# Segment sum with layer norm: 336 sorted groups instead of 324, and both byte casts on ScalarE

### What does this kernel compute?

```python
agg = jax.ops.segment_sum(edge_attr, src, num_segments=6250)   # edge_attr: 206250 x 128 f32
node_in = jnp.concatenate([x, agg], axis=1)
out = (node_in @ W1 + b1) @ W2 + b2
x = _layernorm(x + out, axis=-1)
```

### What does the change do?

336 groups are sorted and 202 stay raw (606 tiles); part A takes 474 raw tiles; a woven group takes 1.6 raw scatters. By the kernel's formulas there are 529 blocks, ten batches of 36 groups (the tenth of 12 groups) and block 413 is the first to wait for part B. The cast of the low byte (`byte0`) moves from VectorE into ScalarE's `take_bytes`, right behind that of `byte1`, and VectorE signals `place` by a semaphore of its own.

```diff
-    Y = 324
+    Y = 336
...
-    PARTS = ((0, 492), (492, TILES))
-    PIECES = ((0, 0, 132), (0, 132, 492), (1, 492, TILES))
+    PARTS = ((0, 474), (474, TILES))
+    PIECES = ((0, 0, 132), (0, 132, 474), (1, 474, TILES))
...
-        return min((12 * slow + 17 * fast) // 10, TILES)
+        return min((12 * slow + 16 * fast) // 10, TILES)
...
-            def take_byte1(g):
+            def take_bytes(g):
...
-                nc.scalar.activation(byte1[:, g % SORTS, :, :], tile_of(g)[:, :, 0:D].bitcast(u8)[:, :, 1::4], ACT.Copy,
-                                     scale=256.0).then_inc(byte1_ready, 1)
+                bytes_in = tile_of(g)[:, :, 0:D].bitcast(u8)
+                nc.scalar.activation(byte1[:, g % SORTS, :, :], bytes_in[:, :, 1::4], ACT.Copy, scale=256.0)
+                nc.scalar.copy(byte0[:, g % SORTS, :, :], bytes_in[:, :, 0::4]).then_inc(bytes_ready, 1)
...
-            def begin_group(g):
-                if g == Y - 1:
-                    dve.wait_ge(rest_loaded, DMA)
-                else:
-                    i = load_of(g)
-                    dve.wait_ge(data_loaded[i % LSLOTS], DMA * (i // LSLOTS + 1))
+
+            def make_place(g):
                 if g >= SORTS:
                     dve.wait_ge(sorted_, g - SORTS + 1)
-
-            def take_byte0(g):
-                nc.vector.tensor_copy(byte0[:, g % SORTS, :, :], tile_of(g)[:, :, 0:D].bitcast(u8)[:, :, 0::4]
-                                      ).then_inc(byte0_ready, 1)
...
+                last.then_inc(place_ready, 1)
...
-                begin_group(g)
                 make_place(g)
-                take_byte0(g)
...
-                pe.wait_ge(byte1_ready, g + 1)
-                pe.wait_ge(byte0_ready, g + 1)
+                pe.wait_ge(bytes_ready, g + 1)
+                pe.wait_ge(place_ready, g + 1)
```

More of the change, by code:

```diff
@@ L365, in bass_segment_sum_resnorm_kernel @@
         key_ready = sem("key_ready")
-        byte0_ready = sem("byte0_ready")
-        byte1_ready = sem("byte1_ready")
+        bytes_ready = sem("bytes_ready")
+        place_ready = sem("place_ready")
         rows_cleared = sem("rows_cleared")
@@ L652, in _ @@
             act.wait_ge(rows_cleared, 1)
-            take_byte1(0)
+            take_bytes(0)
             take_ranks(0, 0, 0)
-            take_byte1(1)
+            take_bytes(1)
             count = 1
@@ L662, in _ @@
                 if g + 2 < Y:
-                    take_byte1(g + 2)
+                    take_bytes(g + 2)
                 act.wait_ge(sorted_, g + 1)
@@ L1005, in _ @@
             finish_slots(0, 0, 0)
-            def begin_group(g):
-                if g == Y - 1:
-                    dve.wait_ge(rest_loaded, DMA)
-                else:
-                    i = load_of(g)
-                    dve.wait_ge(data_loaded[i % LSLOTS], DMA * (i // LSLOTS + 1))
+            def make_place(g):
                 if g >= SORTS:
                     dve.wait_ge(sorted_, g - SORTS + 1)
-            def take_byte0(g):
-                nc.vector.tensor_copy(byte0[:, g % SORTS, :, :], tile_of(g)[:, :, 0:D].bitcast(u8)[:, :, 0::4]
-                                      ).then_inc(byte0_ready, 1)
-            def make_place(g):
                 if g % PART == 0:
@@ L1023, in make_place @@
                 for t in range(T):
-                    nc.vector.tensor_scalar(place[:, g % SORTS, t, :], slot_iota[:, :, :].rearrange("p k r -> p (k r)"),
+                    last = nc.vector.tensor_scalar(place[:, g % SORTS, t, :], slot_iota[:, :, :].rearrange("p k r -> p (k r)"),
                                             slot_f[:, g * T + t:g * T + t + 1], None, ALU.is_equal)
+                last.then_inc(place_ready, 1)
             def make_onehot(n):
```

### What did one profiled run look like?

How to read it: one execution, slowest core, us unless ns; L and a number is a source line. 1 busy time by engine, 2 the same in 40 slices (tenths; PEclk the granted TensorE clock), 3 DMA queues, 4 the chain that set the end, 5 groups by cost and what they waited for, 6 DMA issues and landing times.

```text
span 1647.6 us, 49830 instructions
## 1 busy us (share of the span) xinstructions
PE 1481.1 (90%) x16835; PEld 1350.7 (82%) x16835; DVE 1319.4 (80%) x3655; ACT 786.1 (48%) x2166; POOL 1049.7 (64%) x1014
## 2 busy tenths in 40 slices
PE   7479999889899999899999989998888999949996
PEld 3368888779799988899988889888887888839996
DVE  9879887989877878987987777776656888839887
ACT  6368787676465566566556556554440000000005
POOL 1233677877777777777777777777777777740000
PEclk9689999899999999999999999999999999979998
DMA  9774666678788888888888888888878999948882
GB/s 324 274 253 143 181 199 186 202 237 268 253 258 271 270 259 264 260 264 261 271 265 263 256 277 271 260 258 254 267 233 268 314 310 312 324 128 230 232 231 79
DMA packets 348014, 408.92 MB, mean 248 GB/s; under 512 B 30099, under 2 KB 237074, under 8 KB 347634
## 3 DMA queue, kind: packets, MB, share of 16 engines
q1 hardware_dynamic: 278182, 259.10, 53.4%
q0 software_dynamic: 48144, 133.61, 22.1%
q10 hardware_dynamic: 21436, 13.03, 2.7%
HBM read 252.47 MB, written 153.16 MB: 246 GB/s over the span
## 4 chain that ended last, share of the span: by engine, by line
POOL 39%; PE 25%; issue 16%; DMA 8%; DVE 6%; ACT 5%; POOLq 1%; DVEq 0%; SPq 0%; ACTq 0%
POOL bounce L560 28%; POOL bounce L570 11%; PE p_sort L1251 8%; DMA bounce<-rows,row_at 7%; PE p_sort L1272 3%; PE p_sort L1274 3%; PE p_sort L1270 3%; PE p_y L1251 1%; ACT arena L642 1%; ACT rows L670 1%; ACT rows L669 1%; PE p_raw L1251 1%; PE p_y L1310 1%; DVE place L1024 1%; PE p_last L1270 1%
## 5 line engine op out<-in xcount | busy, mean ns | idle before, releaser
L560 POOL DMA_INDIRECT bounce<-raw,raw_at x642 | 675.2, 1052 | 195.7 <-issue 195.1
L1274 PE MATMUL p_sort<-byte,place 128*128 128x128 bf16 x3888 | 693.6, 220 | 0.0
L1272 PE MATMUL p_sort<-byte,place 128*128 128x128 bf16 x3888 | 693.4, 220 | 0.0
L1032 DVE TENSOR_TENSOR onehot<-node_iota,blk 128x596 f32<-128x596 f32 x526 | 409.4, 778 | 199.8 <-PE p_y L1251 92.2
L1270 PE MATMUL p_sort<-data,place 128*128 128x129 bf16 x2907 | 523.3, 224 | 14.2 <-DVE byte L1017 13.0
L570 POOL DMA_INDIRECT bounce<-rows,row_at x324 | 350.5, 1082 | 150.9 <-issue 78.5
L1272 PEld LDWEIGHTS p_sort<-byte,place 128*128 128x128 bf16 x3888 | 384.4, 99 | 8.0
L1274 PEld LDWEIGHTS p_sort<-byte,place 128*128 128x128 bf16 x3888 | 378.8, 97 | 0.0
L1251 PE MATMUL p_sort<-onehot,blk 128*128 128x149 f32 x2304 | 338.4, 300 | 41.9 <-DVE onehot L1032 36.4
L1251 PEld LDWEIGHTS p_sort<-onehot,blk 128*128 128x128 f32 x2304 | 309.6, 192 | 70.8 <-DMA blk<-bounce 32.3
L1024 DVE TENSOR_SCALAR place<-slot_iota,slot_f 128x512 bf16<-128x512 f16 x972 | 307.9, 371 | 23.9 <-PE p_sort L1274 20.8
(11 more groups left out here) (218 smaller groups left out, 1340.6 us busy)
## 6 DMA issues: line engine op xcount, KB each, us to landing
blk<-bounce SPq DMA_DIRECT2D x526, 258.0 KB
data<-in_edge_attr_dram SPq DMA_DIRECT2D x161, 384.0 KB
raw<-in_edge_attr_dram SPq DMA_DIRECT2D x82, 384.0 KB
bounce<-zeros SPq DMA_DIRECT2D x5, 2064.0 KB, 19.2
bounce<-raw,raw_at POOLq DMA_INDIRECT x642
raw<-in_edge_attr_dram ACTq DMA_DIRECT2D x25, 384.0 KB
bounce<-zeros SPq DMA_DIRECT2D x22, 258.0 KB, 4.3
bounce<-zeros POOLq DMA_DIRECT2D x21, 258.0 KB, 4.6
```

What stands on the lines that cost most here:

```text
L560: pool.indirect_dma_start(out=bounce_e[:, :], out_offset=bass.IndirectOffsetOnAxis(ap=raw_at[:, n:n + 1], axis=0), in_=raw[:, n // T % RGR ...
L1032: nc.vector.tensor_tensor(onehot[:, n % 2, :, :], node_iota[:, :].unsqueeze(1).to_broadcast([P, C, W]), keys.to_broadcast([P, C, W]), ALU. ...
L1272: nc.tensor.matmul(lower(g, k), lhsT=lhsT, rhs=byte1[:, g % SORTS, t, :], start=(t == 0), stop=False)
L1274: last = nc.tensor.matmul(lower(g, k), lhsT=lhsT, rhs=byte0[:, g % SORTS, t, :], start=False, stop=(t == T - 1))
```

### What were the times without the change?

| | |
|---|---|
| median of 3 runs | 1656.57 us (1654.48 to 1658.29) |
| the profiled execution | 1649.21 us, span 1647.6 us |
| busy, of the span | PE 1481.1 us (90%), DVE 1319.4 (80%), GpSimd 1049.7 (64%), ScalarE 786.1 (48%) |
| chain that ended last | POOL 39%, PE 25%, issue 16%, DMA 8%, DVE 6%, ACT 5% |
| row scatters issued, 900 to 1100 us | 55 |
| last row scatter | between 1200 and 1250 us |

### Faster or slower?

The edit saved 1.2% of the run time.

The changed kernel takes 1630.86 us (median of 4, 1628.82 to 1634.76) against 1655.53 us for the kernel before (median of 4, 1647.71 to 1658.29): ratio 0.9878, 95% interval 0.985 to 0.9905. The times of the kernel before spread wider than those of the changed one: 25 later runs of it had a median of 1650.54 us, from 1642.08 to 1657.61.

A forecast was written before the change was run, and what follows sets the result against it. The prediction took GpSimd's scatters as the limit from about 0.2 ms on. Stall removed -23, woven part +10, fewer blocks after the sort -10, cast +4 gave -19 us, so 1637 us, range 1618 to 1653.

The forecast's parts named there:

- GpSimd is the limit of the woven groups: From about 0.2 ms on, GpSimd's indirect scatters bound the kernel; in mid-kernel it is full, at 1.333 us a scatter.
- The way to the other side: TensorE and ScalarE's longer list keep woven groups at 3.60 us: 33 us lost, 1670 us; slower overall given 0.11.
- GpSimd ends 32 us sooner: At the end of GpSimd's scatters: 942 instead of 966, 24 fewer at 1.333 us each, 32 us sooner.
- The woven part 10 us longer: Sort's woven part: from 238 groups of 2.7 scatters to 250 of 2.6, 7.4 more at 1.333 us, 10 us later.
- the 3.60 of the sum: In the kernel before, a woven group of one row scatter and 1.7 raw ones lasts about 3.60 us.
- The stall vanishes, 23 us: Before the last blocks, TensorE and VectorE's 23.4 us wait for the last raw tile should vanish: -23 us.
- The cast's move, 4 us in the early groups: Byte cast moved from VectorE to ScalarE, already 78% busy from 200 to 300 us: 4 us added for groups 10 to 60.
- The sum: Whole kernel: -23 + 10 - 10 + 4 = -19 us, so 1637 us.

### Why was the prediction right, and which terms were off?

**The main cause.** The kernel before ended when GpSimd's 966 scatters were out and the 120 blocks that wait for the last of them were summed; ahead of those blocks TensorE and VectorE stood for 23.4 us. Sorting 12 more groups and leaving 36 fewer raw tiles takes 24 scatters off GpSimd, and 1.6 raw tiles a group put the sort's end and GpSimd's end so that nobody waits. Neither half alone gives the gain: 1.6 tiles with the old 324 groups took 1652.38 us against 1650.54, the stall grown to 46.1 us; 336 groups with 1.7 tiles, both casts on ScalarE, took 1656.02 us, no stall left, but the sort 20.7 us later than with 1.6. (Some 4 to 6 us of that run's time come from the cast's move, as shown below; 336 groups with 1.7 tiles and the cast left on VectorE were not run.) Both halves together, without the cast's move, took 1624.89 us (ratio 0.9837). The forecast of 1637 us from a stall that vanishes was right in its mechanism; 1630.86 us was measured. That its sum came so close is in part luck: two terms were too small by about as much, one on each side.

**GpSimd is the limit of the woven groups: right.** From 450 to 1150 us it has no free time in either kernel: no gap ahead of a scatter is longer than 0.32 us. Its row before and the changed kernel's (POOL is the last of the busy times):

```profile
450.00:1150.00 700.00, 662.24 (x8684) 624.17 (x8684) 552.02 (x1555) 415.70 (x1110) 542.61 (x517) 0.98 0.84 264
```

```profile
450.00:1150.00 700.00, 669.53 (x8869) 631.90 (x8869) 478.44 (x1421) 504.44 (x1337) 545.13 (x509) 0.99 0.84 266
```

Busy time and 0.304 us behind each issue make 542.61 + 517 x 0.304 = 700 us before and 545.13 + 509 x 0.304 = 700 us after. The way to the other side, woven groups that TensorE and ScalarE keep at 3.60 us, fell too: with 1.7 tiles a group in the changed kernel and all else as it is, the groups went from 3.57 to 3.65 us, so 1.6 tiles did shorten them.

**GpSimd ends 32 us sooner: half of it.** Its last scatter moved from 1463.8 to 1448.4 us, 15.4 us. The step that failed priced each of the 24 scatters saved at the mean, 1.333 us, and left that mean as it was. An undisturbed scatter takes 0.96 us and the gap behind it 0.305 us, so 24 fewer are worth 30.4 us. But some issues are held for longer (last section), and this time above 0.96 us, summed over all scatters, rose from 1025.7 - 966 x 0.96 = 98 us to 1016.4 - 942 x 0.96 = 112 us, 14 us more. If it goes by groups, at 98 / 324 = 0.30 us each, 12 more groups bring 4 us of that. The other 10 us were no law of the new mix: with 1.7 tiles the same 942 scatters had 99 us above 0.96, and the last one began 26.3 us sooner than in the kernel before; with the low byte's cast left on VectorE it was 107 us, and 21.5 us sooner. Why it is most in the changed kernel stays open. It cost little at the end, because GpSimd's end was no longer the end.

**The woven part 10 us longer: 22.6 us.** 3.47 us a group were forecast, 3.57 measured; before it was 3.66 and not the 3.60 of the sum. Again the mean was scaled as a whole: with 1.265 us a scatter and 0.24 us of held time a group, 250 groups of 2.6 scatters come to 882 us, 12 us more than before. The rest, some 11 us, is held time that rose to 0.29 us a group. With the low byte's cast left on VectorE a group took 3.55 us and the woven part 887.2 us, so some 6 us of the excess came with the cast's move.

**The stall vanishes, 23 us: right, and a second wait went with it.** The part behind the last group lost 41.3 us: 23.4 us of stall, 9 blocks of 1.16 us, 10.4 us, and 5.1 us of another wait for blocks that the forecast had not seen, just behind the sort's end in the kernel before:

```profile
1249.00 0.78 DVE L1032 TENSOR_TENSOR onehot<-node_iota,blk 128x596 f32<-128x596 f32 x1 [5.10 <-DMA blk<-bounce]
```

By the kernel's formulas that is block 247, nine behind the sort's end, and the first to wait for groups 288 to 323. With 336 groups those are 12 groups further back when block 247 is loaded, and the next such wait, for the tenth batch, stands at block 283. The other 2.4 us are about what the restart behind the stall cost. Stretches of the kernel before (length, busy of PE, PEld, DVE, ACT, POOL, clock, DMA share, GB/s):

```profile
1470.00:1475.00 5.00, 4.52 (x19) 4.55 (x20) 2.93 (x7) 0.00 (x0) 0.00 (x0) 0.53 0.82 238
1475.00:1480.00 5.00, 4.99 (x37) 4.62 (x36) 4.60 (x9) 0.00 (x0) 0.00 (x0) 1.00 0.78 229
```

TensorE had stood idle for 23 us. In the 5 us after that its granted clock was 0.53, near the lower of its two levels (1.2 of 2.4 GHz), and 19 multiplies took 4.52 us; at the pace of the next stretch, with the clock at 1.00, they would have taken 2.6 us, an estimate of 2 us lost. So the two terms that were too small, 13 us in the woven part and 8 us behind it, nearly cancelled.

**The cast's move, 4 us in the early groups: about right in sum.** The kernel before with the cast moved alone took 1654.49 against 1650.54 us (ratio 1.0029); the changed kernel took 6.0 us more than with the cast left on VectorE (1630.86 against 1624.89, from different batches of runs). Where the loss lies is less sure, and not in the early groups alone: the first woven block began at 368.4, 367.9 and 369.5 us in the three kernels with both casts on ScalarE, and at 363.9, 366.4 and 367.4 in the three without. On the means that is 2.7 us, but kernels with the same early code differ by 3.5. The woven part, which the forecast left free of this cost, was 5.8 us longer with the move in the new geometry and 3.4 us in the old one (873.8 against 870.4), each from single profiled executions.

**The sum.** -19 us was forecast. The two profiled executions differ by -14.5 us (+4.5 + 22.6 - 41.3 - 0.3), the medians of their runs by -24.7, and against the 25 later runs of the kernel before it is -19.7. The profiled execution of before, 1649.21 us, lies below the median of its runs.

### What carries over to other kernels?

Where two queues end in a common tail, find which of them the tail waits for, and move work so that both arrive together: here the wait in front of the last blocks could be read off one line of the timeline, and lowering the rate alone, from 1.7 to 1.6 tiles, moved the wait (from 23.4 to 46.1 us) and not the end. Freeing an engine that isn't the limit, VectorE from 80% to 71%, gained nothing, loaded ScalarE instead (48% to 55%) and cost some 4 us. And a mean time per issue should be split into the undisturbed issue and the time for which others hold it before it is scaled to another mix.

### What was not expected of the hardware?

A scatter's issue has two lengths, and the long one mostly goes with VectorE. From the timeline of the changed kernel (GpSimd and VectorE alone):

```profile
906.55 0.96 POOL L560 DMA_INDIRECT bounce<-raw,raw_at  x1 [0.30 <-issue]
907.77 0.78 DVE L1024 TENSOR_TENSOR onehot<-node_iota,blk 128x596 f32<-128x596 f32 x1 [2.44 <-PE p_y L1241]
907.82 1.72 POOL L570 DMA_INDIRECT bounce<-rows,row_at  x1 [0.30 <-issue]
908.61 0.31 DVE L1033 TENSOR_TENSOR arena<-arena,p_y 128x149 f32 x1
908.83 0.87 DVE L1015 TENSOR_SCALAR place<-slot_iota,slot_f 128x512 bf16<-128x512 f16 x3
909.84 0.96 POOL L560 DMA_INDIRECT bounce<-raw,raw_at  x1 [0.30 <-issue]
910.88 0.78 DVE L1024 TENSOR_TENSOR onehot<-node_iota,blk 128x596 f32<-128x596 f32 x1 [1.18 <-PE p_raw L1241]
911.10 1.39 POOL L560 DMA_INDIRECT bounce<-raw,raw_at  x1 [0.30 <-issue]
911.73 0.31 DVE L1033 TENSOR_TENSOR arena<-arena,p_raw 128x149 f32 x1
911.96 0.89 DVE L1015 TENSOR_SCALAR place<-slot_iota,slot_f 128x512 bf16<-128x512 f16 x3
```

and, from the same kernel, an issue that was not held:

```profile
860.91 0.96 POOL L560 DMA_INDIRECT bounce<-raw,raw_at  x1 [0.30 <-issue]
...
860.99 0.97 DVE L1015 TENSOR_SCALAR place<-slot_iota,slot_f 128x512 bf16<-128x512 f16 x3
```

The two long issues, 1.72 us (to 909.54) and 1.39 us (to 912.49), are those near whose end the three `place` operations begin, 1.01 and 0.86 us behind the start of the issue; they are held till 0.16 and 0.36 us before these operations end. Where the operations begin early in an issue, as at 860.99, it takes 0.96 us all the same. Counted over 460 to 1140 us of the changed kernel: `place` began 0.60 to 1.05 us behind the start of 94 scatters, and 79 of these took more than 1.05 us; it began in the first 0.5 us of 54, and 3 of these did. In the kernel before it is 69 of 90 and none of 57. About a fifth of the long issues (a quarter before) end outside any `place` stretch, so it is not the only cause. The Trainium skill, page "SBUF — State Buffer", section "Who interferes with whom", says that VectorE in a two-port mode, which `tensor_scalar` can enter, and GpSimd block each other for a whole instruction, and that a DMA issued by GpSimd then starves for the port on which its descriptors are written. The trace agrees with it in part: the issues held are held while `place` runs, but an issue in whose first half `place` begins does not wait, and hardly holds `place` up (the three take 0.98 us on average then, against 0.92 where an issue is held). No run here took `place` away, so the cause is argued and not shown.

The time above 0.96 us, from the stretch 450 to 1150 us, is 542.61 - 517 x 0.96 = 46.3 us before, over 700 / 3.657 = 191 groups: 0.24 us a group. In the four other kernels that were run it is 0.24 to 0.25 with 1.6 as with 1.7 tiles, which speaks for a loss by groups; in the changed kernel it is 0.29. There more issues met `place` in their last part (79 held, against 62 to 69 in the others), and why stays open. Taking the cast off VectorE did not lower it: 0.24 us a group in the kernel before with the cast moved alone.
